# Routed feed-forward: a four-block last unit finished by slot, all tokens summed by accumulating DMAs during it, routing weights carried behind the gathered rows

**Profiler page.** One profiled execution on the slowest core, in us unless ns is written; L12 is line 12 of the kernel. 1 busy time (PEld: TensorE's weight loads), 2 busy tenths in 40 slices (PEclk: granted clock), 3 DMA queues, 4 the chain that ended last, 5 costly groups with the idle time before them and its releaser, 6 DMA issues.

```text
span 1119.8 us, 16703 instructions; the slowest of 8 cores (1079.8 to 1119.8 us)
## 1 busy us (share of the span) xinstructions
PE 937.9 (84%) x6009; PEld 538.2 (48%) x6009; DVE 444.2 (40%) x951; ACT 336.3 (30%) x516; POOL 256.4 (23%) x295
## 2 busy tenths in 40 slices
PE   3899999988979814999999999999799799999400
PEld 1363464634634402454544645566576576675200
DVE  4584676958857461212212122121121121221295
ACT  4351264553542311312213122122122122220066
POOL 2000011025034635213231321321222322111400
PEclk9889879898899855999999999999899899999755
DMA  9992277045033677599996795996757657031395
GB/s 176 195 240 83 56 171 188 1 149 115 1 114 75 111 153 168 86 160 203 147 170 161 124 161 130 163 208 120 160 104 134 152 114 139 30 123 48 95 320 202
DMA packets 35201, 152.58 MB, mean 136 GB/s; under 512 B 11438, under 2 KB 11566, under 8 KB 30128
## 3 DMA queue, kind: packets, MB, share of 16 engines
q0 software_dynamic: 24688, 111.32, 52.3%
q1 hardware_dynamic: 10432, 40.19, 10.8%
HBM read 415.84 MB, written 23.07 MB: 392 GB/s over the span
## 4 chain that ended last, share of the span: by engine, by line
PE 67%; DVE 10%; issue 9%; DMA 7%; ACT 4%; another core or an unknown queue 1%; POOL 1%; DVEq 1%; ACTq 0%; SPq 0%; POOLq 0%
PE U L475 24%; PE U L490 23%; PE U L255 11%; DMA W<-wx,WIDX 4%; PE U L410 3%; PE U L269 3%; DMA W<-wv 2%; DVE W L1032 2%; PE U L450 1%; PE U L291 1%; DVE W L531 1%; ACT W L1139 1%; DVE W L584 1%; ACT W L1129 1%
## 5 line engine op out<-in xcount | busy, mean ns | idle before, releaser
L475 PE MATMUL U<-F,W 128*128 128x128 bf16 (+2 forms) x2560 | 294.2, 278 | 33.5 <-issue 16.1
L490 PE MATMUL U<-W,F 128*128 128x512 bf16 x1280 | 282.3, 379 | 0.0
L475 PEld LDWEIGHTS U<-F,W 128*128 128x128 bf16 x2560 | 214.8, 100 | 114.3 <-issue 40.8
L255 PE MATMUL U<-F,W 128*128 128x512 bf16 x896 | 208.9, 396 | 25.3 <-DVE F L516 18.2
L1190 ACT ACTIVATE F<-U 128x512 bf16<-128x512 f32 x160 | 95.5, 597 | 342.5 <-PE U L475 307.2
L490 PEld LDWEIGHTS U<-W,F 128*128 128x128 bf16 x1280 | 123.8, 98 | 142.2
L999 DVE TENSOR_TENSOR F<-F 128x512 bf16<-128x512 bf16 x160 | 68.1, 426 | 247.8 <-ACT F L1190 236.4
L255 PEld LDWEIGHTS U<-F,W 128*128 128x128 bf16 x896 | 89.9, 102 | 140.6 <-issue 45.9
L1006 DVE CAST F<-U 128x1024 bf16<-128x1024 f32 x40 | 49.0, 1224 | 244.9 <-PE U L490 244.9
L1282 POOL DMA_INDIRECT W<-wx,WIDX x80 | 80.7, 1009 | 277.5 <-PE U L475 184.0
L1197 ACT ACTIVATE F<-U 128x1024 bf16<-128x1024 bf16 x38 | 38.8, 1021 | 155.0 <-PE U L450 96.9
(11 more groups left out here) (193 smaller groups left out, 615.8 us busy)
## 6 DMA issues: line engine op xcount, KB each, us to landing
F<-xt SPq DMA_DIRECT2D x4, 2052.0 KB, 12.7
W<-xr SPq DMA_DIRECT2D x16, 512.0 KB, 6.3
W<-F POOLq DMA_DIRECT2D x16, 512.0 KB, 8.7
W<-wx POOLq DMA_DIRECT2D x4, 2048.0 KB
W<-z POOLq DMA_DIRECT2D x16, 512.0 KB, 14.4
out<-W SPq DMA_DIRECT2D x16, 512.0 KB, 2.9
W<-wo SPq DMA_DIRECT2D x1, 4096.0 KB, 25.5
x<-W SPq DMA_DIRECT2D x16, 256.0 KB, 2.1
```

Source lines behind the costliest of these rows:

```text
L255: ins = T_.matmul(P[bank], w[:, kc, col * 128:(col + 1) * 128], x[:, kc, :], start=(kc == 0), stop=(kc == KC - 1))
L475: ins = T_.matmul(P[q % 3][:, i * cols:(i + 1) * cols], w[:, k, (hb % 8) * 128:(hb % 8 + 1) * 128], XTT[g % 2][:, k, off:off + cols], star ...
L490: ins = T_.matmul(P[4 + 2 * (blk % 2) + half], HT[:, k, off:off + 128], w[:, k, :], start=(k == 0), stop=(k == HC - 1))
```

**Timings so far.**

- time, median of 3 runs: 1121.55 us (1120.42 to 1128.75)
- profiled execution: its time, its span on the slowest core (core 5): 1121.38 us, 1119.8 us
- spans of the eight cores: 1079.8 to 1119.8 us
- granted TensorE clock, mean by core: 0.899 to 0.914
- TensorE busy with matmuls (core 5): 937.9 us, 84%
- VectorE, ScalarE, GpSimd busy: 444.2, 336.3, 256.4 us
- last matmul ends, by the chain: about 1049 us
- first load of z issued, first final sum starts: 1053.7 us, 1058.84 us

**Computes.**

```
x = layernorm(x + attn(x))            # recurrent token mixing, then out projection
def moe(xf):                          # 8 experts, top 2, hidden 2048
    scores = sigmoid(xf @ gate_w.T)
    _, sel = top_k(scores + expert_bias, 2)
    top_scores = take_along_axis(scores, sel, -1)
    for e in range(8):
        w_t = sum(where(sel == e, top_scores, 0), -1)
        h = square(relu((xf * w_t[:, None]) @ w_up[e].T))
        acc = acc + h @ w_down[e].T
    return acc
x = layernorm(x + moe(x))
```

**Modification.** The order of units is changed so that the last one has four blocks (36 to 39). Three parts go with it:

- Routing weights: the squared scores (8 f32 values, 32 bytes) are stored behind each row of x1, whose rows become 1040 elements long, and come in with the gathered rows. VectorE picks each slot's weight, and the copy out of PSUM multiplies by it, so z holds weighted rows.
- Sums: each piece of OUT is loaded with x1 (bf16 to f32), and then the two z rows are added to it by accumulating DMAs, 32 in all, which are issued once block 35 has been scattered. Moments come from bn_stats. VectorE's squares of the last unit stand between the first of these.
- The last unit isn't scattered to z. Its gathered input rows stand in for its z rows. Its four blocks are finished in SBUF by slot: stand-in row + the token's other z row + weighted PSUM, then the norm, and the finished rows overwrite the tokens' rows of out by indirect DMAs after the 16 plain stores.

```diff
-GROUPS = [[(4, g), (1, g)] for g in range(4)] + [[(2, 2 * g - 8), (2, 2 * g - 7), (1, g)] for g in range(4, 8)]
+GROUPS = ([[(4, g), (1, g)] for g in range(3)] + [[(2, 2 * g), (2, 2 * g + 1), (1, 3 + g)] for g in range(4)]
+          + [[(1, 7), (4, 3)]])
 # tensor: n runs over the units
             for n in range(NLIST + 1):
-                if n < NLIST:
+                if n < TAIL:
                     up_unit(n)
                 if n > 0:
                     for b in range(WIDTH[n - 1]):
                         if FIRST[n - 1] + b + GBLK < NBLK:
                             rows_t(FIRST[n - 1] + b + GBLK)
                         down_block(n - 1, b)
+                if n == TAIL:
+                    up_unit(n)
 # vector
             def rows_out(blk):
                 eng.wait_ge(*at("p_dn", blk, 1))
+                eng.wait_ge(*at("v_ws", blk))
                 if blk >= YRING:
                     eng.wait_ge(ysem[blk % YRING], 16 * (blk // YRING))
-                V.tensor_copy(YB[blk % YRING], U[2 + blk % 2][:, :]).then_inc(*up("v_yb", blk))
+                V.tensor_scalar(YB[blk % YRING], U[2 + blk % 2][:, :], weight(blk), None, ALU.mult
+                                ).then_inc(*up("v_yb", blk))
+            def finals(i):
+                for k in range(i, i + 2):
+                    eng.wait_ge(tsem[k], 48)
+                    bn(k, OUT[:, k, :])
+                for k in range(i, i + 2):
+                    aggregate(k)
+                spread(i, 2)
+            def before(b):
+                if b == 0:
+                    eng.wait_ge(*at("p_up", PFIRST[NLIST] - 1))
+                eng.wait_ge(osem[b], 16)
+                V.tensor_tensor(ROWS4[:, b, :], XG[:, (TAILBLK + b) % RING, 0:C], XG[:, b, 0:C], ALU.add
+                                ).then_inc(*up("v_pre1", b))
+            def tail_rows(b):
+                blk = TAILBLK + b
+                eng.wait_ge(*at("p_dn", blk, 1))
+                eng.wait_ge(*at("v_pre1", b))
+                eng.wait_ge(*at("v_ws", blk))
+                V.scalar_tensor_tensor(ROWS4[:, b, :], U[2 + blk % 2][:, :], weight(blk), ROWS4[:, b, :],
+                                       ALU.mult, ALU.add).then_inc(*up("v_yb", blk))
+                eng.wait_ge(*at("v_yb", blk))
+                bn(NSUB + b, ROWS4[:, b, :])
+                aggregate(NSUB + b)
+                spread(NSUB + b, 1)
+            squares(TAIL, range(0, 12))
+            finals(0)
+            squares(TAIL, range(12, 14))
+            scales(0, 2)
+            finals(2)
+            squares(TAIL, range(14, 16))
...
+            finals(14)
+            scales(14, 2)
+            tail_rows(3)
+            scales(NSUB + 3, 1)
 # gpsimd
+            def token_rows(i):
+                if i == 0:
+                    eng.wait_ge(*at("p_dn", GBLK * (NGRP - 1) - 1, 1))
+                G.dma_start(OUT[:, i, :], x1_d[128 * i:128 * i + 128, 0:C]).then_inc(tsem[i], 16)
+            def add(i, k):
+                eng.wait_ge(tsem[i], 16 + 16 * k)
+                G.dma_start(OUT[:, i, :], z_d[256 * i:256 * i + 256, :].rearrange("(p k) c -> p k c", k=2)[:, k, :],
+                            accum_op=ALU.add).then_inc(tsem[i], 16)
+            def tail_out(b):
+                if b == 0:
+                    eng.wait_ge(sem["d_out"], 16 * NSUB)
+                eng.wait_ge(*at("a_row", b))
+                G.indirect_dma_start(out_d, bass.IndirectOffsetOnAxis(OIDX[:, b:b + 1], 0), ROWS4[:, b, :], None,
+                                     bounds_check=last_out, oob_is_err=False).then_inc(sem["d_rows"], 16)
+            load(TAIL, 0)
+            load(TAIL, 1)
+            for b in range(4):
+                stand_in(b)
+            scatter(TAILBLK - 2)
+            for i in range(8):
+                token_rows(i)
+            load(TAIL, 2)
+            load(TAIL, 3)
+            scatter(TAILBLK - 1)
+            for i in range(8, NSUB):
+                token_rows(i)
             for r in range(YRING):
-                eng.wait_ge(ysem[r], 16 * len(range(r, NBLK, YRING)))
-            for i in range(NSUB):
-                G.dma_start(YA[:, 2 * i:2 * i + 2, :],
-                            z_d[256 * i:256 * i + 256, :].rearrange("(p k) c -> p k c", k=2)
-                            ).then_inc(tsem[i], 16)
-            for i in range(NSUB):
-                eng.wait_ge(tsem[i], 16)
+                eng.wait_ge(ysem[r], 16 * len(range(r, TAILBLK, YRING)))
+            eng.wait_ge(sem["d_fill"], 16 * 4)
+            for i in range(4):
+                add(i, 0)
+            for i in range(NSUB):
+                add(i, 1)
+                if i + 4 < NSUB:
+                    add(i + 4, 0)
+                if 4 <= i < 8:
+                    other(i - 4)
+            for b in range(4):
+                tail_out(b)
+            eng.wait_ge(sem["d_rows"], 16 * 4)
```

More of the change, by code:

```diff
@@ L11 @@
 U8 = mybir.dt.uint8
+U16 = mybir.dt.uint16
 AF = mybir.ActivationFunctionType
@@ L57 @@
 OUTSIDE = 16384
+XROW = C + 16
+TAIL = NLIST - 1
+TAILBLK = FIRST[TAIL]
+assert WIDTH[TAIL] == 4
 assert FIRST[NLIST] == NBLK and all(FIRST[m[0]] == GBLK * g for g, m in enumerate(MEMBERS))
@@ L132, in build_once @@
         XTN = KC * (TT + 1)
-        F8 = sb("F8", [128, 4 * XTN + 6 * 8192 + 4096], U8)
+        F8 = sb("F8", [128, 4 * XTN + 6 * 8192 + 4352], U8)
         CONST = sb("CONST", [128, CSTW], F32)
@@ L146, in build_once @@
         SIDX = sb("SIDX", [128, NBLK], I32)
-        WW1 = sb("WW1", [128, NSUB], F32)
-        WW2 = sb("WW2", [128, NSUB], F32)
+        GW = sb("GW", [128, 4 * NE], F32)
         RT = sb("RT", [128, 320], F32)
@@ L159, in build_once @@
         LOADED = LASTS
+        OH = HOT[:, 0:640].bitcast(F32)
+        WSLOT, MOM, BNS = [HOT[:, a:b].bitcast(F32) for a, b in ((640, 720), (720, 880), (880, 928))]
+        WJUNK = HOT[:, 928:944].bitcast(F32)
+        XIDX, OIDX = [HOT[:, a:a + 8].bitcast(I32) for a in (944, 952)]
         def c(name, a=0, b=None):
@@ L213, in part @@
             return PART6[m % 4 - 2]
-        XG = F8[:, 0:16384].bitcast(BF16).rearrange("p (n c) -> p n c", n=RING)
-        XTT = [F8[:, 16384 + 10240 * i:26624 + 10240 * i].bitcast(BF16).rearrange("p (k t) -> p k t", k=KC)
+        XG = F8[:, 0:16640].bitcast(BF16).rearrange("p (n c) -> p n c", n=RING)
+        XTT = [F8[:, 16640 + 10240 * i:26880 + 10240 * i].bitcast(BF16).rearrange("p (k t) -> p k t", k=KC)
                for i in range(2)]
[L218 to L224, removed]
+        HT = F8[:, 37120:57600].bitcast(BF16).rearrange("p (k t) -> p k t", k=HC)
+        RE = [F8[:, 57600 + 1024 * i:58624 + 1024 * i].bitcast(BF16) for i in range(2)]
+        YB = [F8[:, 59648 + 2048 * i:61696 + 2048 * i].bitcast(BF16) for i in range(YRING)]
         OUT = W8[:, 0:4 * SL].bitcast(F32).rearrange("p (n c) -> p n c", n=NSUB)
+        ROWS4 = W8[:, 4 * SL:5 * SL].bitcast(F32).rearrange("p (n c) -> p n c", n=4)
         U = [st.enter_context(nc.psum_tensor(f"U{i}", [128, 1024], F32)) for i in range(4)]
@@ L235, in build_once @@
         ysem = [st.enter_context(nc.semaphore(f"y{i}")) for i in range(YRING)]
-        tsem = [st.enter_context(nc.semaphore(f"ya{i}")) for i in range(NSUB)]
+        tsem = [st.enter_context(nc.semaphore(f"sum{i}")) for i in range(NSUB)]
+        osem = [st.enter_context(nc.semaphore(f"other{b}")) for b in range(4)]
         xrsem = [sem["d_xr0"], sem["d_xr1"], sem["d_xr2"], sem["d_xr3"]]
@@ L486, in down_block @@
                     eng.wait_ge(*at("v_yb", blk - 2))
+                if blk == TAILBLK:
+                    eng.wait_ge(*at("v_yb", TAILBLK - 1))
                 for half in range(2):
@@ L724, in masks @@
                 yield
[L725 to L730, removed]
+                V.tensor_tensor(TM, BOTH[:, :], SC, ALU.mult).then_inc(*up("v_mask", t, "w"))
+                eng.wait_ge(*at("v_mask", t, "w"))
+                if t > 1:
+                    eng.wait_ge(sem["d_gw"], 16 * (t - 1))
+                V.tensor_tensor(GW[:, :], TM, SC, ALU.mult).then_inc(*up("v_mask", t, "gw"))
+                yield
             def places(t):
@@ L949, in _ @@
-            V.tensor_copy(view(LOADED, NOW + 6, [HALF, 2], [3, 2]), view(U[3], 52, [1, 2], [2, 2])
-                          ).then_inc(*up("v_tab", "e", 3))
-            eng.wait_ge(*at("v_tab", "e", 3))
+            V.tensor_copy(RT[:, 256:256 + NBLK], P[6][:, 16:16 + NBLK]).then_inc(*up("v_tab", "e"))
+            eng.wait_ge(*at("p_count", 2))
+            PLACED, FREE = RT[:, 128:128 + NBLK].bitcast(I32), RT[:, 192:192 + NBLK]
+            V.tensor_scalar(PLACED, P[0][:, 64:64 + NBLK], 1.0, 0.0, ALU.subtract, ALU.max
+                            ).then_inc(*up("v_tab", "placed"))
@@ new lines, in _ @@
+            V.tensor_scalar(FREE, P[0][:, 64:64 + NBLK], 0.0, float(4 * TC), ALU.is_equal, ALU.mult
+                            ).then_inc(*up("v_tab", "free"))
+            eng.wait_ge(*at("v_tab", "placed"))
```

(231 more changed lines are left out.)

39 lines of the change are left out of this document (7 added, 32 removed).

**Outcome.** Slower: a run takes 9.0% more time than it did.

The changed kernel took 1226.86 us (median of 4 runs, 1222.44 to 1231.03). The ratio to the kernel before is 1.0903, 95% interval 1.0814 to 1.0993: 9% slower. The profiled execution took 1225.81 us; its slowest core is core 7 with 1224.3 us (1110.5 us before), and the cores lie between 1139.5 and 1224.3 us, where before they lay between 1079.8 and 1119.8 us. In some executions the cores of one die show a lower granted clock and the kernel takes some per cent longer, whatever the kernel; such runs are left out of every comparison here.

What follows compares the result with a forecast made beforehand. DMA engines were taken as the bound from about 987 us: x1 loads to 1009, accumulates and stores to 1093, the tail to 1109, plus 1 to 2 us for weights and table, giving 1111 us (1082 to 1136).

Steps and rivals of the forecast that it cites:

- TensorE's work stays the same, so the new bound is the DMA engines from about 987 us on: From where block 34 is done, about 987 us: matmul work unchanged, the DMA engines set the time.
- The same step in the end: Before the accumulates: DMA engines bound from about 987 us, with 16 loads of x1 filling 987 to 1009 us.
- An accumulate at 2.0 us, 84 us with the stores between them: During the last unit: 32 accumulates at 2.0 us, 65 us, plus 19 us of stores, ending at 1093 us.
- The rival price, 2.8 us: Each accumulate costs 2.8 us whatever its source's type, 90 us of them, end near 1136 us; no separate chance given.
- The reason given for the price: In the accumulating DMAs: each reads its destination as well; estimated 2.0 us with a bf16 source, at worst 2.8 us.
- Loads of x1 from 987 to 1009 us: Ahead of the accumulates: 16 loads of x1 at 1.4 us each fill 987 to 1009 us.
- 16 us behind the last accumulate: At the end: moments, scale, last store, then four scatters of finished rows, about 16 us, from 1093 to 1109 us.
- the prediction's 1109 us: End of the sum after the four final scatters, before 1 to 2 us for weight columns and longer routing table.
- the forecast gain: Over the whole kernel: the summed end at 1109 us lies 11 us under the span of before.
- 70 us of serial work moved under the last 55 us of matmuls: At the end: sums move beside the last 55 us of matmuls, where DMA engines were 0.19 busy; VectorE loses two passes.
- The last matmuls, which wait for PSUM behind the sums: In the last unit: these matmuls and VectorE's 20 tiles of moments and four sums fit inside the DMA-bound time.
- The weights carried behind the rows and the longer table at 1 to 2 us: In the routed part: weight columns and the longer routing table cost 1 to 2 us, giving 1111 us.

**Why the prediction was wrong.**

It forecast 1111 us (1082 to 1136) and the kernel took 1226.86 us.

**The step that failed: "TensorE's work stays the same, so the new bound is the DMA engines from about 987 us on".** The prediction took the time at which the last four blocks begin from the kernel before, as if the new list of units cost nothing, and its sum has no term for the list at all. The work of TensorE did stay the same, but its waits and its granted clock did not. A load of weights is skipped where the unit's expert is the one already held. The new list parts single-block units from the unit that holds the same expert's weights, so 4 to 16 quarters of experts, 2 MB each, are loaded twice. On core 7, the slowest, the point where the last four blocks begin came 83.3 us late, with 24.8 MB more through the DMA engines from 660 us on, their busy share up from 0.66 to 0.89, and TensorE idle for 74 instead of 10 us; against the same 2499 matmuls without repeated loads, 59 us more were idle and 16 us more went by at a clock of 0.91 instead of 0.96. The weights loaded a second time are the main cause. The kernel before with nothing but its single blocks moved in the same way became slower by 9.3% (interval 9.0 to 9.6%), against 9.0% for the whole change; the changed kernel with each single block behind its own expert (the paired kernel) was back at 1.0048 times the kernel before (1.0022 to 1.0075). It could have been worked out before any run, from the list of units and the skipped loads. Before, the DMA engines had a third of that stretch free (111 of 325 us); after, they were busy for 147 us more (406 x 0.89 - 325 x 0.66), which doesn't fit. The loads also come close together: at the changed kernel's 170 GB/s and 0.89 busy, the 8.4 MB of one returning expert fill the DMA engines for 44 us by my estimate, and the block that they serve is some 14 us of TensorE's work.

**The same step in the end.** The sum let the rows of x1 be the only traffic in front of the accumulates. On five cores the last unit's weights stood there too, because another expert's single block came just before, and the first accumulate waited 34 to 38 us for a scatter to land behind them. With only the last single block put before the unit of the same expert this wait was 1.4 to 2.5 us and the ratio fell from 1.0903 to 1.0734, some 19 us.

**An accumulate at 2.0 us, 84 us with the stores between them.** Near: 1.88 us for 512 KB from bf16 rows, and 82 us from the first accumulate to the last one's landing in the paired kernel. The rival price, 2.8 us, didn't come. With the accumulates made plain loads (1.30 us for 512 KB) that kernel took 1097.5 and 1100.4 us against 1114.2 us, so their form alone is worth 14 to 17 us. The reason given for the price, that an accumulate reads its destination as well, was not tried apart.

**Loads of x1 from 987 to 1009 us.** Their end was put 3.5 us too late: in the paired kernel the first accumulate was issued at 1005.5 us, 10.3 us after the last four blocks began.

**16 us behind the last accumulate.** Half of what it is: 32.2 us in the paired kernel. Moments, the last block's row pass and two scales take 12.5 us to the last store (1100.2 us), store and its wait 3.8 us (1103.95 us), four scatters of finished rows 7.7 us until the last has landed, and 8.3 us pass in which the profile shows no work. With the measured pieces the sum is 1005.5 + 82.2 + 32.2 = 1119.9 us, the span of the paired kernel, where the prediction's 1109 us had 3.5 us more ahead of the accumulates, 2 us more in them, and 16 us less behind. So without the repeated loads this term would have been the one that took the forecast gain away.

**70 us of serial work moved under the last 55 us of matmuls.** It did move, and nothing was gained. From the start of the last four blocks to the end the paired kernel takes 124.7 us on its slowest core, where the kernel before takes 126.1 us. The longest part of the stretch is now bound by DMA (busy share 1.07 between 1030 and 1082 us there, and 14 to 17 us less with cheaper transfers): x1 rows, 32 accumulates and 16 stores, where before 16 loads and 16 stores ran beside VectorE. The last matmuls, which wait for PSUM behind the sums, did fit inside: the last one starts at 1083.6 us, before the last accumulate has landed. In the kernel before, the DMA share of the 70 us end was 0.68; what VectorE was spared, the queue took.

**The weights carried behind the rows and the longer table at 1 to 2 us.** Nothing speaks against it: on core 5 the last four blocks begin 1.5 us later in the paired kernel than in the kernel before (995.2 and 993.7 us). They weren't tried alone.

**What to carry to other kernels.**

- When a change reorders a list of work, go through everything that is kept from one item to the next (loaded weights, a skipped load, a set of slots) and count the loads on every core before costing the part that the change is about. The count of landed transfers of one size, 34 against 38 to 50, shows it.
- Work moved beside matmuls is not free when it changes from VectorE to DMA: sum the queue's work of the whole stretch and compare it with the stretch that it replaces. Here 126 us became 125 us, and the whole kernel was no faster.
- A small DMA on which others depend can stand in the queue behind what was issued ahead of it (38.6 us for a scatter behind 8 MB of weights, 6.0 us without them). Where large loads aren't needed yet, issue them behind it; this order was not tried here, only their absence.

**What the runs showed of the hardware.**

- An accumulating DMA's price depends on its source: 1.88 us for 512 KB of f32 sums from bf16 rows in DRAM, against 2.8 us from f32 rows in SBUF and 1.30 us for the plain load of the same bf16 rows. Whether the type or the place of the source makes the difference was not tried.
- The profile page's "HBM read" did not show the repeated weights: 415.84 MB with 25 MB more in the queue (the kernel before with its single blocks moved) and 415.84 MB without. The packets of the queue were as many, 24688: 1536 more of them had 16 KB and 1536 fewer had 4 bytes, so a skipped row still leaves a packet. Megabytes by queue show it.
- Weights are f32 in DRAM and bf16 in SBUF, so each byte written is two read. From 515 to 660 us in the kernel before, core 7, the engines were 0.86 busy at 155 GB/s written:

```profile
515.00:660.00 145.00, 139.26 (x886) 74.27 (x884) 27.96 (x49) 31.21 (x46) 36.88 (x38) 0.98 0.86 155
```

By the records 17.8 MB of this are weights, and 4.75 MB are gathered and scattered rows, which cross DRAM once. That is 40 MB through DRAM in 125 us of busy time, some 323 GB/s. The Trainium skill, page "DMA: Bandwidth & Descriptors", section "Specifications", gives a limit of about 358 GB/s of HBM per core. This stretch stays 10% under it, so it agrees with the limit but doesn't show it. Plain loads from bf16 rows to f32 reached 404 GB/s written, for 202 GB/s read.
- The last 8.3 us of the span, behind the last scatter's landing, are alike in the changed kernel and in the paired one (1212.18 + 3.8 to 1224.3 us, 1107.81 + 3.8 to 1119.9 us). What they are stays open.
